# A decoder layer on one core: the second half of each segment's attention moved into the next segment, x transposed two segments ahead

## The diff under test

Four things are changed, and nothing else:

- In the new `ORDER` a capital letter is a step of the segment before. So `t2`, `t3`, `m1`, `a0` of a segment are now done in the next iteration, among its score steps, and `y` follows in the same iteration, later than before. `t0`, `t1` and `m0` stay in their own iteration, but later.
- `x` is done for segment s + 2 in iteration s, and `xT` has two buffers. The start-up list `BEFORE` has the two x steps of segment 1 at its end.
- The list runs for one iteration more, and a tile's piece of attention steps, which is spread over the cross-attention's dots, now ends behind the second `y` of its last segment and no longer at the end of that segment's iteration. `load`, `ss`, `sr`, `wl`, `wc`, `wx` keep their places within an iteration.
- `LAYER` begins with two dots where it had seven.

```diff
-BEFORE = "w0 x0 x1 g w1 p0 w2 p1 w3 p2 r0 w4 p3 r1 w5 p4 r2 p5 r3 wo".split()
-ORDER = "g x0 x1 s0 z0 p0 n0 s1 z1 p1 t0 n1 s2 r0 p2 t1 n2 s3 m0 r1 p3 t2 n3 p4 r2 t3 m1 r3 p5 a0".split()
+BEFORE = "w0 x0 x1 g w1 p0 w2 p1 w3 p2 r0 w4 p3 r1 w5 p4 r2 p5 r3 wo x0 x1".split()
+ORDER = "g0 T2 s0 p0 n0 p1 T3 s1 M1 p2 r0 n1 A0 s2 t0 r1 p3 Y0 n2 t1 m0 s3 r2 p4 Y1 x0 n3 p5 x1 r3".split()
...
+    for step in ORDER:
+        kind, k = step[0], int(step[1:])
+        n = {"x": s + 2, "p": s + 1, "r": s + 1, "g": s + 1}.get(kind, s - 1 if kind.isupper() else s)
+        if 0 <= n < SEGS:
+            yield ("gain", n) if kind == "g" else (kind.lower(), n, k)
...
-LAYER = (". . . . . . . n1s0 . n1s1 . n1a . n1r0 . n1r1 . n1r2 . n1n . . . tx0 . tx1 . . cq0 ...
+LAYER = (". . n1s0 . n1s1 . n1a . n1r0 . n1r1 . n1r2 . n1n . . . tx0 . tx1 . . cq0 ...
...
-    for T in range(TILES):
-        own = []
-        for b in range(NB):
-            steps = list(segment_steps(T * NB + b))
+    own = []
+    for s in range(SEGS + 1):
+        T, b = divmod(s, NB)
+        steps = list(segment_steps(s))
...
-            own += steps
-        if T + 1 == TILES:
-            own += [("y", SEGS - 1, 0), ("y", SEGS - 1, 1)]
-        work += mixed(list(cross_steps(T - 1)), [[step] for step in own]) if T else own
+        for step in steps:
+            own.append(step)
+            if step[0] == "y" and step[1] % NB == NB - 1 and step[2] == 1:
+                done = step[1] // NB
+                work += mixed(list(cross_steps(done - 1)), [[step] for step in own]) if done > 0 else own
+                own = []
...
-        xT = sb("x_transposed_split", [P, 2, KD, SEG], F16)
+        xT = sb("x_transposed_split", [P, 2, 2, KD, SEG], F16)
...
-                            ins = pe.matmul(at, xT[:, zx, h, :], wqkv[:, zw, h, ch * 512:(ch + 1) * 512],
+                            ins = pe.matmul(at, xT[:, s % 2, zx, h, :], wqkv[:, zw, h, ch * 512:(ch + 1) * 512],
...
-                    dve.scalar_tensor_tensor(out=xT[:, 1, k, :], in0=at[:, 0:P], scalar=QKV_X, in1=xT[:, 0, k, :],
+                    dve.scalar_tensor_tensor(out=xT[:, n % 2, 1, k, :], in0=at[:, 0:P], scalar=QKV_X, in1=xT[:, n % 2, 0, k, :],
...
-                    act.activation(xT[:, 0, k, :], at[:, 0:P], ACT.Copy, scale=QKV_X).then_inc(s_xhi, 1)
+                    act.activation(xT[:, n % 2, 0, k, :], at[:, 0:P], ACT.Copy, scale=QKV_X).then_inc(s_xhi, 1)
```

More of the change, by code:

```diff
@@ L48 @@
 QKV_X, QKV_W, OUT_X, OUT_W = 16.0, 64.0, 16.0, 64.0
-BEFORE = "w0 x0 x1 g w1 p0 w2 p1 w3 p2 r0 w4 p3 r1 w5 p4 r2 p5 r3 wo".split()
-ORDER = "g x0 x1 s0 z0 p0 n0 s1 z1 p1 t0 n1 s2 r0 p2 t1 n2 s3 m0 r1 p3 t2 n3 p4 r2 t3 m1 r3 p5 a0".split()
+BEFORE = "w0 x0 x1 g w1 p0 w2 p1 w3 p2 r0 w4 p3 r1 w5 p4 r2 p5 r3 wo x0 x1".split()
+ORDER = "g0 T2 s0 p0 n0 p1 T3 s1 M1 p2 r0 n1 A0 s2 t0 r1 p3 Y0 n2 t1 m0 s3 r2 p4 Y1 x0 n3 p5 x1 r3".split()
 def segment_steps(s):
[L62 to L77, removed]
+    if s < 0:
+        first = True
+        for step in BEFORE:
+            kind, k = step[0], step[1:]
+            if kind == "w":
+                yield ("w", len(CHUNKS) if k == "o" else int(k))
+            elif kind == "g":
+                yield ("gain", 0)
+            elif kind == "x":
+                yield ("x", 0 if first else 1, int(k))
+                first = first and k == "0"
+            else:
+                yield (kind, 0, int(k))
+        return
+    for step in ORDER:
[3 more added lines that the diff above has]
+            yield ("gain", n) if kind == "g" else (kind.lower(), n, k)
 CONTEXT = "ck . cv . cb0 . cb1 . cb2 . cb3 .".split()
-LAYER = (". . . . . . . n1s0 . n1s1 . n1a . n1r0 . n1r1 . n1r2 . n1n . . . tx0 . tx1 . . cq0 . cq1 . . cs00 . . cs01 . . cs10 . . ce0 cs11 . . "
+LAYER = (". . n1s0 . n1s1 . n1a . n1r0 . n1r1 . n1r2 . n1n . . . tx0 . tx1 . . cq0 . cq1 . . cs00 . . cs01 . . cs10 . . ce0 cs11 . . "
          "ca00 . ca01 . ca02 . ce1 cs20 . cw0 . cs21 . . ca10 . ca11 . ca12 . ce2 cs30 . cw1 . cs31 . . "
@@ L131, in attention_steps @@
         work += [("sr", 0, 0), ("sr", 0, 1), ("sr", 0, 2), step] if step[0] == "gain" else [step]
-    for T in range(TILES):
-        own = []
-        for b in range(NB):
-            steps = list(segment_steps(T * NB + b))
[L136 to L149, removed]
-            own += steps
-        if T + 1 == TILES:
-            own += [("y", SEGS - 1, 0), ("y", SEGS - 1, 1)]
-        work += mixed(list(cross_steps(T - 1)), [[step] for step in own]) if T else own
+    own = []
+    for s in range(SEGS + 1):
+        T, b = divmod(s, NB)
+        steps = list(segment_steps(s))
+        if T + 1 < TILES:
+            if b == 0:
+                steps = [("load", T + 1)] + steps
+            if b < 2:
+                steps = steps[:9] + [("ss", T + 1, 2 * b)] + steps[9:18] + [("ss", T + 1, 2 * b + 1)] + steps[18:]
+            if b == 2:
+                steps = steps[:6] + [("sr", T + 1, 0)] + steps[6:11] + [("sr", T + 1, 1)] + steps[11:16] + [("sr", T + 1, 2)] + steps[16:]
+        m = s - 3
+        if 0 <= m < 3 * E:
+            steps = [("wl", m)] + steps[:16] + [("wc", m)] + steps[16:]
+        if 0 <= m - 1 < 3 * E:
+            steps = steps[:3] + [("wx", m - 1)] + steps[3:]
+            if m < 3 * E:
+                steps = steps[1:4] + [steps[0]] + steps[4:]
+        for step in steps:
[4 more added lines that the diff above has]
+                own = []
     return work
```

## What the kernel has to compute

```python
x = layernorm(x + self_attention(x))          # rms norm, rope, 16 heads of 64, segments of 128 keys + 16 memory keys
x = layernorm(x + cross_attention(x, ctx))    # 16 heads of 16, 77 context rows of width 192
x = layernorm(x + experts(x))                 # 8 experts of width 352, the best 2 for each token, and a shared one
```

```python
qkv = (x * rsqrt(mean(x * x) + eps) * g) @ w_qkv.T       # q and k then go through rope
scores = q @ concat(mem_k, k).T * DIM_HEAD ** -0.5       # masked causally
out = softmax(scores) @ concat(mem_v, v) @ w_out.T
```

## Baseline

| | us |
|---|---|
| median of 3 runs | 1706.45 (1689.18 to 1715.66) |
| profiled execution, its own time | 1703.7 |
| its span in the trace | 1701.5 |
| TensorE busy | 1432.0 (84%) |
| VectorE busy | 908.2 (53%) |
| ScalarE busy | 838.0 (49%) |
| GpSimd busy | 610.8 (36%) |
| granted TensorE clock, mean | 0.939 |

### Its profile

How to read it: one execution, slowest core, us unless ns; L and a number is a source line. 1 busy time by engine, 2 the same in 40 slices (tenths; PEclk the granted TensorE clock), 3 DMA queues, 4 the chain that set the end, 5 groups by cost and what they waited for, 6 DMA issues and landing times. The chain is left out here.

```text
span 1701.5 us, 30160 instructions
## 1 busy us (share of the span) xinstructions
PE 1432.0 (84%) x10360; PEld 1003.3 (59%) x10360; DVE 908.2 (53%) x2391; ACT 838.0 (49%) x2365; POOL 610.8 (36%) x631
## 2 busy tenths in 40 slices
PE   3988898888889888888888898889668899999975
PEld 1555565566557556655565576567436677766743
DVE  5455455645656455565645445554234454466465
ACT  3545554555555454545456555555225544444422
POOL 1434433443453334334425433343235042231070
PEclk9999999989999898999999999999689999999987
DMA  6070001100100110010001001000571253344241
GB/s 188 2 267 20 19 20 61 37 20 31 51 19 19 61 37 12 27 62 20 19 19 61 19 19 57 27 10 24 183 268 62 69 189 130 105 144 146 91 131 43
DMA packets 101536, 118.60 MB, mean 70 GB/s; under 512 B 17942, under 2 KB 90179, under 8 KB 101392
## 3 DMA queue, kind: packets, MB, share of 16 engines
q1 hardware_dynamic: 81376, 75.80, 13.8%
q10 hardware_dynamic: 13872, 24.09, 4.4%
q0 software_dynamic: 6144, 16.79, 3.0%
HBM read 64.61 MB, written 52.04 MB: 69 GB/s over the span
## 5 line engine op out<-in xcount | busy, mean ns | idle before, releaser
L1037 POOL TENSOR_TENSOR roped<-rot_cos,rot_sin 128x512 f32<-128x512 f32 x128 | 165.6, 1293 | 460.5 <-DVE rot_sin L1224 460.5
L1096 PE MATMUL ps_work<-w_qkv_split,x_transposed_split 128*128 128x512 f16 x1152 | 301.1, 400 | 26.3 <-DVE x_transposed_split L1209 17.8
L1348 ACT ACTIVATE probs<-ps_s,score_bias 128x144 f32<-128x144 f32 x512 | 187.5, 379 | 260.4 <-DVE score_bias L1228 260.0
L1096 PEld LDWEIGHTS ps_work<-w_qkv_split,x_transposed_split 128*128 128x128 f16 x1152 | 116.7, 103 | 142.3 <-issue 56.3
L1124 PE MATMUL ps_work<-identity,probs 128*128 128x128 f32 x512 | 86.2, 295 | 100.3 <-POOL probs L1046 99.5
L1221 DVE TENSOR_TENSOR rot_cos<-ps_work,rope_scaled 128x512 f32<-128x512 f32 x128 | 88.2, 689 | 120.0 <-PE ps_work L1096 112.7
L1046 POOL TENSOR_TENSOR probs<-probs,sum_reciprocal 128x512 f32<-128x512 f32 x128 | 133.1, 1040 | 48.9 <-DVE sum_reciprocal L1235 48.9
L1124 PEld LDWEIGHTS ps_work<-identity,probs 128*128 128x128 f32 x512 | 61.6, 150 | 136.7 <-issue 129.2
L536 POOL TENSOR_TENSOR x_scores<-x_scores,x_max 128x1232 f32<-128x1232 f32 x32 | 72.3, 2259 | 172.6 <-DVE x_max L723 172.6
L1525 POOL DMA_INDIRECT x_scores<-values_by_expert,pair_place x64 | 62.2, 971 | 179.2 <-DMA values_by_expert<-pairs_out 128.1
L1240 DVE SCALAR_TENSOR_TENSOR ads_out_transposed_split<-ps_work,ads_out_transposed_split 128x512 f16<-128x512 f32 x64 | 44.2, 691 | 148.4 <-ACT ads_out_transposed_split L1364 147.3
(11 more groups left out here) (230 smaller groups left out, 3042.4 us busy)
## 6 DMA issues: line engine op xcount, KB each, us to landing
expert_split<-expert_weights_split ACTq DMA_DIRECT2D x27, 384.0 KB, 2.6
tokens_by_expert<-zero_rows SPq DMA_DIRECT2D x2, 4992.0 KB, 25.6
x_then_y<-tokens_by_expert SPq DMA_DIRECT2D x78, 128.0 KB
values_by_expert<-pairs_out SPq DMA_DIRECT2D x78, 128.0 KB
x_then_y<-in_x SPq DMA_DIRECT2D x8, 512.0 KB, 4.5
x_rows<-x_heads_then_x SPq DMA_DIRECT2D x8, 512.0 KB, 2.8
x_split_rows<-x_transposed_split SPq DMA_DIRECT2D x8, 512.0 KB, 2.9
x_split_loaded<-x_split_rows SPq DMA_DIRECT2D x8, 512.0 KB, 6.4
```

The source lines that it names most:

```text
L1037: pool.tensor_tensor(roped[:, k, :, :].rearrange("p h (s j) -> p s h j", s=2), rot_a[:, k % 2, :].rearrange("p (s h j) -> p s h j", s=2, h=8),
L1096: ins = pe.matmul(at, xT[:, zx, h, :], wqkv[:, zw, h, ch * 512:(ch + 1) * 512], start=(h == 0 and z == 0), stop=(h == KD - 1 and z == 2))
L1348: ins = act.activation(prob[:, 4 * k + h, :], ps_s[:, h % 2, (h // 2) * NK:(h // 2 + 1) * NK], ACT.Exp, bias=nm[:, 4 * k + h:4 * k + h + 1 ...
```

## A guess before measuring

TensorE was taken to set the pace, losing time by standing still and by running below full clock. From 1703.7 us, 140 us gained and 82 us lost gave 1646 us; the 8-in-10 range was 1583 to 1697 us.

## Timing with the edit

Run time went down by 2.8%.

The changed kernel takes 1655.95 us (median of 4 runs, 1651.16 to 1659.04) against 1708.96 us for the kernel before, run beside it. The ratio is 0.972, with a 95% interval of 0.965 to 0.979: faster. The forecast was 1646 us. The profiled execution took 1659.04 us, with a span of 1656.8 us, 44.7 us less than before.

A forecast was written before the change was run, and what follows sets the result against it.

The forecast's parts named there:

- step 1: Transposes of the probabilities: more work between score step and transposes removes 93 of 98.1 us of TensorE's waiting.
- step 2: x transposed two segments ahead: TensorE's 9.2 us of waits before a segment's first projection go; the transposes only move.
- steps 3 and 8: TensorE's clock: 38 us given back as the transposes' waits go, 12 us lost behind seven new gaps.
- Step 4: At `a`: ScalarE's copy of the memory probabilities stands behind the score step's exponentials, so TensorE waits; 20 us lost.
- Step 6: First norm's scaling on ScalarE ahead of the memory copy makes `a`, or x1's transposes, late; 21 us lost.
- Step 9: Tile borders: cross work begins later and the last piece has less attention work; 4 us lost, x's load nothing.
- step 5: First score step, now close behind the last `r`, waits for ScalarE's copy of the keys; 13 us lost.
- step 7: Cross-attention steps: their waits on VectorE, GpSimd and ScalarE are covered by fewer microseconds; 12 us lost.
- Hidden waits: Rival: cross steps hide the new waits at `a` and the score step, clock stays up; 1587 us, chance 0.25.
- The wait only moves: Rival: `a`, the first score step and x1's transposes take over most of the waiting; 1690 us, chance 0.17.
- Blocked chains: Rival: GpSimd blocks VectorE's norm chains more often, 2.5 us in each of 14; 1676 us, chance 0.10.
- Slower: Rival: ScalarE and VectorE stand still at `a`, delaying the next score step, 5.8 us a segment; 1744 us, chance 0.05.

The follow-up runs named there:

- before_x_two: The kernel before with x transposed two segments ahead into two buffers and nothing else; 1719.54 us, ratio 1.004 to the kernel before.
- x_two_head: x_one_ahead with x transposed two segments ahead instead of one, at the same place, the head of an iteration; 1631.99 us, ratio 0.956.
- x_one_ahead: The changed kernel with x transposed one segment ahead again, its steps at the head of the iteration; 1634.45 us, ratio 0.961.
- r_early: The changed kernel with the last transposes of the keys put ahead of the last projection and the second x transpose; 1662.28 us, ratio 0.977.
- dots7: The changed kernel with the seven leading dots of `LAYER` back instead of two; 1659.34 us, ratio 0.969.
- m_late: The changed kernel with `m1` moved later, directly ahead of `a`; 1694.61 us, ratio 0.995 to the kernel before.

## Review

### Why the prediction was right, and where it was not

**The transposes (step 1)** went as forecast: 93 of 98.1 us were to go, 96.9 went.

**x two ahead (step 2)** was to give 9 us. Its waits did vanish, 9.2 us. That this is a gain was wrong: before_x_two shows that in the old order it is worth nothing, and x_two_head against x_one_ahead that it is worth nothing in the new one. And the place where the change put the steps cost 21 to 24 us, which I had taken as "only move"; this cost has no line of its own in the sum below, it lies in the waits and the clock counted there.

**The clock (steps 3 and 8)** was to give back 38 - 12 = 26 us. The mean of the mixed stretch went from 0.94 to 0.95, where I had named 0.96 to 0.97. By the time at the lower level (133 to 113 us) 10 us came back; all of the matmul time together fell by 19.7 us. The new gaps are fewer but longer.

**`a` behind `m`, and the scaling (steps 4 and 6)** were two right mechanisms, and a third was missing: 20 + 21 = 41 us were written down, and 49.8 + 10.8 = 60.6 us were measured at L1144 and L590, where before had 2.1. Step 4 was too large: most segments in the mixed stretch don't wait there, and what is left when the others are taken off is 15 us. Step 6 was too small: 23.1 us at `a` in three tiles and 10.8 at `tx` in the four others, 34 us against 21. I had counted from the end of the score step 4.7 us of chain against 1.9 of cover, and took VectorE to be ready; in fact it reached the minimum 5.2 us late (608.19 against the score step's end at 603.0), since the norm's operations and a rotation stand ahead of it, 2.9 us of it by the three blocked operations. So a piece is up to 7.9 us and not 2.8.

**The load of x** is the third. Step 9 costed it at nothing, as x is wanted two segments later; but its squares are wanted at once, and 12.0 us at `a` stand behind it, 7.7 of them ScalarE's own wait for the load.

**The keys (step 5)**: 13 us written down, 10.6 measured. But r_early shows that these waits cost nothing by themselves, as others take their place.

**The cross steps (step 7)**: 12 us written down, and 4 for the borders (step 9). L618 (14.6 us) was not among the waits of the earlier trace rows, and L1108 has 4.4 us that were not there; the output's 12.9 us (L624) are 8.5 + 6.1 now (L630), and 6.7 us before the router's matmuls (L668) are gone. All waits not named elsewhere rose by 18 us together, against the 16 of the two steps. dots7 finds the leading dots to be worth nothing; the border itself was not tried alone.

**The sum.** 58 us were forecast and the profiled execution gained 44.7. 32 of the forecast were idle time, and 25.4 were measured. To the bad side missed `a` with the scaling and the load (41 written down, 58.5 more than before) and the cross steps and borders (2), 19 us; to the good side the transposes (4), the keys (2) and the score steps' old waits, put at no change (16.8 to 10.7), 12.5 us. The other 26 of the forecast were the clock, and 19.7 were measured as matmul time, of which the clock explains 10. So most of the mechanisms were right, and the closeness of the number is partly luck: errors of both signs, and a cost of the place of x that no step described.

**The rivals.** Hidden waits (1587 us): out, 49.8 us stand at `a`. The wait only moves (1690 us): of 106 us gone, 81 came back as idle time, so it was most of the truth in kind, and less in size. Blocked chains (1676 us): the blocking is there and lies on the path of the longest wait, but it is hardly more frequent than before and no larger. Added up from 150 to 1200 us, the single operations on 128x4 numbers that took over 0.5 us are 37 with 36.5 us beyond 0.2 us each before, and 40 with 34.5 us after. Slower (1744 us): m_late shows its mechanism at work, 1695 us, and still not slower than before.

### What to carry to other kernels

Where engines walk one list in order, moving a wait away asks what the next in line waits for: list for each step of the bounding engine what stands ahead of its releaser in the releaser's queue, loads included. A short copy that the bounding engine needs soon belongs ahead of anything that waits for a third engine, but not ahead of its own input; here one such step moved by one place was worth nearly as much (46 us) as the whole reordering (53). A group of small waits that is removed in a place full of others can be taken over by these: in r_early 10 us of pieces under 1.3 us went, and nothing was gained.

### What the runs showed of the hardware

A wait costs more than itself: in m_late idle time grew by 23 us and the attention by 33. The clock can fall behind a shorter gap and stay up behind a longer one: a gap of 1.83 us before the router's matmuls at 585.05 us of the kernel before was followed by 4 us at 0.50 (588 to 592 us), while a gap of 3.01 us that ended at 536.5 us was not followed by any fall up to 544 us. The time of one kernel varies with its clock as well: on one chip, runs of the kernel before took 1688.2 us at a mean of 0.951 and 1711.7 us at 0.937.

```profile
585.05 2.33 PE L668 MATMUL ps_work<-router_w,x_transposed 128*128 128x9 f32 x16 [1.83 <-issue]
```

```profile
588.00:592.00 4.00, 4.00 (x14) 0.50 0.98 302
```
